# Router and sampling-offset weights stored at their own width, with products that wide, in a fused two-layer decoder

## The diff under test

The two weight tensors become 128 x 8 and 128 x 80, the products stream 8 and 80 columns in place of 128, each sequence's product still beginning 128 columns after the one before. Two memsets go, and with them the wait of the two loads for the zeroed tensors; the counts of that semaphore become 9 and 4. VectorE's reads are the same. Tensors placed behind the two in SBUF lie 480 and then 672 bytes lower.

```diff
--- before.py
+++ after.py
@@ -294,10 +294,10 @@
         keys, k_ = packed("keys", NKP)
         keyrow = k_["keyrow"]
         iskey = k_["iskey"]
-        w3_gate = sb("w3_gate", [D, P])
+        w3_gate = sb("w3_gate", [D, NE])
         w3_fc = sb("w3_fc", [D, NE, NF * P])
         w3_proj = sb("w3_proj", [P, NE, NF, D])
-        w5_off = sb("w5_off", [D, P])
+        w5_off = sb("w5_off", [D, HS])
         bias1 = sb("bias1", [P, H, P])
         qscale1 = sb("qscale1", [P, 1])
         qbias1 = sb("qbias1", [P, 1])
@@ -425,7 +425,7 @@
         stored = signal("output_stored", 32, 32)
 
         NLOAD = [0, 0]
-        NZ = 11
+        NZ = 9
         NPREP = 7
         chain = {"x": signal("vector_chain", CHAIN[0]), "y": signal("vector_chain2", CHAIN[1])}
 
@@ -445,9 +445,8 @@
                 load(keys[:, :], a["keys"], w2_loaded, 1)
                 load(w3_fc[:, :, :], a["L0_ffn_fc_w"].rearrange("e d f -> d e f"), w2_loaded, 1)
                 load(w3_proj[:, :, :, :], a["L0_ffn_proj_w"].rearrange("e (c p) d -> p e c d", p=P), w2_loaded, 1)
-                sp.wait_ge(zeroed, NZ)
-                load(w3_gate[:, 0:NE], a["L0_ffn_gate_w"], w2_loaded, 1)
-                load(w5_off[:, 0:HS], a["w5_offT"], w2_loaded, 1)
+                load(w3_gate[:, :], a["L0_ffn_gate_w"], w2_loaded, 1)
+                load(w5_off[:, :], a["w5_offT"], w2_loaded, 1)
 
             load(early[:, :], a["early"], w_loaded, 0)
             load(rows[:, :], a["rows"].broadcast_to([P, rows.shape[1]]), w_loaded, 0)
@@ -585,7 +584,7 @@
                     transpose_x(g, 2, xs)
                 elif step == "gates":
                     pe.wait_ge(em(("xT", 2)), product_read(g, ("xT", 2)))
-                    project_rows(g, "gate", w3_gate[:, :], cols(xT), P)
+                    project_rows(g, "gate", w3_gate[:, :], cols(xT), NE)
                 elif step[0] in ("a1", "a2"):
                     if step == ("a1", 0):
                         pe.wait_ge(em("q1T"), product_read(g, "q1T"))
@@ -673,7 +672,7 @@
                     project_rows(g, "q5", w5_q[:, :], cols(xT2), D)
                 elif step == "off":
                     pe.wait_ge(em("q5T"), product_read(g, "q5T"))
-                    project_rows(g, "off", w5_off[:, :], cols(qT2), P)
+                    project_rows(g, "off", w5_off[:, :], cols(qT2), HS)
                 elif step == "uT":
                     pe.wait_ge(uu_ready.sem, uu_ready.at(g, 1))
                     pe.wait_ge(em("uT"), bank_free(g, "uT"))
@@ -825,10 +824,10 @@
             pool.sem_inc(inputs_used.sem, 1)
             pool.sem_inc(ln_ready.sem, 1)
             pool.sem_inc(stored.sem, 32)
-            for zeros in VM[:, :, :, :], cT[:, :, :], w3_gate[:, :], w5_off[:, :], PT[1][:, :, :], \
+            for zeros in VM[:, :, :, :], cT[:, :, :], PT[1][:, :, :], \
                     zero64[:, :]:
                 pool.memset(zeros, 0.0).then_inc(zeroed, 1)
-            pool.wait_ge(zeroed, 6)
+            pool.wait_ge(zeroed, 4)
             for slot in range(2):
                 for half in range(2):
                     area1 = VM[:, slot, half, :]
```

## The computation

```python
# layer 0, mixture of 8 experts, the top 2 kept
gates = jax.nn.softmax(xt @ gate_w, axis=-1)            # gate_w: 128 x 8
top_v, top_i = jax.lax.top_k(gates, K)
top_v = top_v / jnp.sum(top_v, axis=-1, keepdims=True)
h = jax.nn.gelu(jnp.einsum('nd,edf->enf', xt, fc_w), approximate=False)
eo = jnp.einsum('enf,efd->end', h, proj_w)
...
# layer 1, deformable cross attention: 16 heads x 5 sampled places
Qp = jnp.einsum('bqd,ed->bqe', q, Wq) + bq
off = jnp.einsum('bqd,ed->bqe', Qp, Woff) + boff         # Woff: 80 x 128
...
loc_x = jnp.mod(ref + off + loc, sign_lens[:, None, None, None])
```

## The kernel as it stood

| | before |
|---|---|
| time, median of 3 | 1824.08 us (1823.22 to 1830.75) |
| profiled execution, its own time | 1822.03 us |
| span of the profile | 1820.2 us |
| TensorE matmul (PE) busy | 1565.7 us, 86% |
| TensorE weight load (PEld) busy, overlaps PE | 1213.0 us, 67% |
| VectorE (DVE) busy | 1419.8 us, 78% |
| ScalarE (ACT) busy | 684.2 us, 38% |
| GpSimd (POOL) busy | 641.7 us, 35% |

### Profiler output for the unedited kernel

The page is one execution under the profiler, slowest core; times in us unless marked ns, Lnnn a source line. Parts: engine busy times, 40 slices in busy tenths (PEclk is TensorE's granted clock), DMA queues, the critical chain, the costliest instruction groups (busy, mean ns, idle before and its releaser), DMA issues. The chain is left out here.

```text
span 1820.2 us, 38533 instructions
## 1 busy us (share of the span) xinstructions
PE 1565.7 (86%) x15488; PEld 1213.0 (67%) x15488; DVE 1419.8 (78%) x3223; ACT 684.2 (38%) x1381; POOL 641.7 (35%) x914
## 2 busy tenths in 40 slices
PE   6789979999889979899799997899798997998363
PEld 4567668667677668676687666776687765866252
DVE  4543889779896898878897798968988788976595
ACT  3443434435334443434344353343434343442100
POOL 8300743127430544107431264305441073410050
PEclk9889979999789988999799998999888998999656
DMA  6000022000310013000220003100031002200040
GB/s 216 1 1 1 1 71 78 1 16 1 93 57 1 16 29 93 29 11 7 75 75 1 16 1 93 57 1 16 22 100 29 1 16 66 76 9 7 21 128 6
DMA packets 27558, 69.94 MB, mean 38 GB/s; under 512 B 3160, under 2 KB 14456, under 8 KB 27000
## 3 DMA queue, kind: packets, MB, share of 16 engines
q1 hardware_dynamic: 27384, 67.49, 12.6%
HBM read 64.73 MB, written 2.75 MB: 37 GB/s over the span
## 5 line engine op out<-in xcount | busy, mean ns | idle before, releaser
L494 PE MATMUL ps<-pt,VM 96*128 96x128 f32 (+1 forms) x2048 | 278.2, 282 | 4.1 <-issue 4.1
L877 POOL TENSOR_TENSOR KM<-kT,early 128x512 f32<-128x512 f32 (+1 forms) x256 | 229.5, 904 | 106.8 <-PE ps L494 100.5
L494 PEld LDWEIGHTS ps<-pt,VM 96*128 96x128 f32 (+1 forms) x2048 | 256.0, 197 | 8.0 <-issue 6.9
L494 PEld LDWEIGHTS ps<-tab,hit 80*128 80x128 bf16 x7680 | 212.8, 99 | 58.1 <-issue 22.0
L494 PEld LDWEIGHTS ps<-w_proj,hT 128*128 128x128 f32 x2048 | 236.9, 192 | 20.2 <-issue 19.6
L494 PE MATMUL ps<-KM,qT 128*128 128x308 f32 (+1 forms) x512 | 238.3, 560 | 4.6 <-POOL KM L877 2.1
L494 PE MATMUL ps<-tab,hit 80*128 80x32 bf16 x7680 | 215.5, 181 | 28.7 <-DVE hit L1305 14.6
L785 ACT ACTIVATE hT<-ps 128x512 f32<-128x512 f32 x256 | 152.9, 597 | 230.8 <-PE ps L494 230.2
L494 PE MATMUL ps<-xT,w_fc 128*128 128x512 f32 x512 | 239.6, 609 | 0.1
L494 PE MATMUL ps<-w_proj,hT 128*128 128x128 f32 x2048 | 237.7, 275 | 0.0
L930 POOL TENSOR_TENSOR scratch<-scratch 128x160 f32<-128x160 f32 x256 | 148.3, 602 | 213.6 <-DVE scratch L1212 212.0
(11 more groups left out here) (161 smaller groups left out, 2243.2 us busy)
## 6 DMA issues: line engine op xcount, KB each, us to landing
hit<-u_rows SPq DMA_DIRECT2D x128, 400.0 KB, 3.7
xin<-in_x_dram SPq DMA_DIRECT2D x8, 256.0 KB, 3.1
w_fc<-in_L_ffn_fc_w_dram SPq DMA_DIRECT2D x1, 2048.0 KB, 18.9
out_dram<-xs SPq DMA_DIRECT2D x16, 128.0 KB, 1.9
late<-in_late_dram SPq DMA_DIRECT2D x1, 1453.0 KB, 12.0
ctxin<-in_ctx_dram SPq DMA_DIRECT2D x8, 154.0 KB
hT<-in_mask_BxS_if_dram SPq DMA_DIRECT2D x1, 1232.0 KB, 12.8
bias<-in_c_bias_dram SPq DMA_DIRECT2D x1, 1024.0 KB, 8.9
```

The source lines that it names most:

```text
L494: return pe.matmul(o, lhsT, rhs, start=start, stop=stop)
L877: pool.tensor_tensor(KM[:, i % 4, :, 0:nk], spread_rows(kT[:, b * nk:(b + 1) * nk], HC), headmask[:, c * HC:(c + 1) * HC].unsqueeze(2).bro ...
```

## Forecast, written ahead of the run

It took TensorE to bound the gates' stretch, with VectorE's gate chain waiting; 1.5 us from the gates plus at most half of 0.8 us from the offsets summed to 1.9 us, giving 1822 us, range 1815 to 1828.

## On the chip

New time over old: 1.0048, so close to no change.

| | before | after |
|---|---|---|
| time, median of 13 each | 1823.64 us (1822.48 to 1830.75) | 1834.21 us (1830.12 to 1837.21) |
| ratio, 95% interval | | 1.0048 (1.0037 to 1.0060) |
| span of the profile | 1820.2 us | 1834.0 us |
| PE busy | 1565.7 us | 1581.4 us |
| DVE / ACT / POOL busy | 1419.8 / 684.2 / 641.7 us | 1420.3 / 683.8 / 644.4 us |

The change costs 0.48%, 10.6 us. The profiled executions lie 13.8 us apart in their spans. TensorE grew by 15.7 us of busy time, though fewer columns are streamed.

A forecast was written before the change was run, and what follows sets the result against it.

The forecast's parts named there:

- the clock rises at its own moment: TensorE at the gates: the clock's return has its own timing, so work behind starts earlier at the low clock.
- a third of a small gain: Gates' products: about a third of the 1.6 to 2.4 us saved returns, leaving 1.5 us on the chain.
- the 1.6 to 2.4 us: Gates' products at half clock: narrowing saves 0.2 to 0.3 us a group over eight groups.
- the 1.5 us: Gain left on the chain from the gates' products after about a third of 1.6 to 2.4 us returns.
- 1824.08 us less 6 us: Faster case: loads don't set the pace, gates halve; with the offsets about 6 us passed on at best, 1817 us.
- the 0.5% that was held likeliest: Whole kernel: a time within 0.5% of before, chance 0.87.
- The loads set the pace: Gates' and offsets' records: each further weight load adds about 0.11 us at full clock, so narrowing saves little.
- some 0.2 us at the lower clock: Gates' products at half clock: narrowing saves 0.2 to 0.3 us a group.
- The memsets were worth nothing: Two memsets of 0.21 us, done before the first tokens land: removing them saves nothing.
- The slower case: Tensors behind the weights move, engines interleave otherwise: DMA or VectorE work costs 8 x 1.2 us, 1833 us; chance 0.06.

## Afterwards

### Why the prediction was wrong

It said 1822 us, a gain of 1.9 us; the change cost 10.6 us (1823.64 to 1834.21 us, ratio 1.0048).

**The main cause.** TensorE stands at its lower clock (0.50, 1.2 GHz) when the gates' products begin: it has waited some 3.5 us for a layer norm, and made the transposes of the tokens and one head's sampled products since. With 128 columns streamed behind each weight load it returned to 2.4 GHz 1.0 to 1.5 us after the first of them in five of the seven groups that have both layers beside each other, and after 4.3 us in two. With 8 columns it returned 4.9 to 8.3 us after it in all seven. The tables' and experts' products behind the gates then ran at half rate: the tables' first four records took 2.00 us in place of 1.03, and all of the experts' first layers 248.1 us in place of 239.6. The stage of gates and experts took 592.9 us over the seven groups in place of 577.9, 15.0 us more, where the profiles' spans differ by 13.8.

**That it is the clock, and not what moves with it.** Four things bear on it. First, the kernel before shows it untouched: in its groups with the clock back after 1.0 to 1.5 us the stage took 82.1 to 82.4 us, in the two with 4.3 us it took 83.5 us, and the one group of the changed kernel with an earlier return than the rest, 4.9 us, took 83.5 us too. At the full 8.3 us it took 85.1 us, and the stage's time at the lower clock rose from 6.4 to 13.8 us, (85.1 - 82.1) / 7.4 = 0.41 us lost for each. Second, the narrow products alone, with tensors, clears and loads as before, gave 1832.2 us (ratio 1.0039, 1.0024 to 1.0054), and the offsets' narrow products alone 1824.78 us (0.9998), so neither memory nor the offsets did it. Third, the narrow kernel with the tables' products moved ahead of the gates' took 1825.87 us, ratio 0.9994 (0.9979 to 1.0009): its clock came back during the tables' products in five of seven groups, and those stages took 82.7 to 83.0 us with gates of 8 columns; the two with a late clock took 84.5 to 84.6 us. Fourth, it isn't only that the groups began at other places. Groups can be compared whose clock had fallen equally long before the gates' first product, behind the same wait and the same work: 8.76 us before it the clock was back after 1.5 us with 128 columns, 8.74 us before it after 8.3 us with 8; 8.97 us before it after 1.3 us with 128 columns and after 4.7 us with 64; 5.83 us before it after 1.0 us with 128 and after 7.8 us with 8 and 120 in turn.

**The step that failed** is the one that said the clock rises at its own moment, whatever the products carry. From it the prediction gave back a third of a small gain, where the change moved that moment by up to 7.4 us. It had the row that warned: the granted clock was 0.54 over the gates' stretch and 1.00 right behind it, so the clock returned while just those columns streamed. The Trainium skill, in TensorE: Matmul & The Clock Gate, section "What's actually happening", says that the clock gate follows how busy the array has been of late; the runs agree in so far as work of the same place and length, TensorE shown as busy for all of it, got its clock back early with 128 columns behind a load and late with 8 (ratio 1.0048). The busy time that the profile shows doesn't tell it: TensorE was busy for all of 8.30 us at a granted clock of 0.50.

Smaller slips stand beside it. Two thirds of the 1.6 to 2.4 us are 1.1 to 1.6 us, so the 1.5 us was near the upper end, and 1824.08 us less 6 us is 1818 us and not 1817. The 0.48% still lies within the 0.5% that was held likeliest, which is no merit: the change went the other way, and the time lies outside the 1815 to 1828 us.

**What held.** The loads set the pace. Eight gate records of 8 columns took 1.85 us at the lower clock and 0.95 us at the higher one; at 64 columns they took 1.95 us, at 128 between 1.59 us, part of it at the higher clock, and 2.05 to 2.08 us, all at the lower. So narrow records do save some 0.2 us at the lower clock, as forecast. At the lower clock a record followed the last after (1.85 - 0.361) / 7 = 0.213 us, while the array streams 8 columns. The Trainium skill, in the same page, section "LDWEIGHTS (loading the stationary operand)", prices a load by its columns over 1.2 GHz, which makes an estimate of 107 ns for 128; the trace agrees at the higher clock, where two float32 loads in a row took 0.30 us and one 0.19 us, and shows twice that at the lower clock. The offsets' records fell from 9.2 to 8.8 us, 0.4 us in all, and none of it reached the end. The memsets were worth nothing, as said.

**The slower case** was named with a chance of 0.06 and 1833 us, near the measured time, but for another reason: 480 and 672 bytes by which tensors moved. With the addresses of before and narrow products the loss remained, so that mechanism isn't at work. The right time there was chance.

**What stays open.** The width isn't all that decides when the clock returns; where a group starts counts too. In the kernel before, the same work got the clock back after 1.0 us where it had fallen 5.86 to 5.87 us before the gates' first product, and after 4.3 us where it had fallen 5.94 to 5.95 us before it. The Trainium skill, in TensorE: Matmul & The Clock Gate, section "What's actually happening", says that the moment depends on where the first matmul falls in a window that runs by itself; the trace agrees with these two times. The place also bears on why, with the tables' products first, the wide kernel (1833.54 us) lost to the narrow one (1825.87 us): at like places the wide one still got its clock sooner, 2.2 us after the gates' first product against 5.7 us, but in five of seven groups of the narrow one it was back before the gates' products began, in the wide one in one of seven. That covers 4.4 of the 8.6 us between their spans. What sets those places, and whether they are the same in every execution, isn't shown: each kernel was traced once, and the kernel before took 1820.74 to 1835.62 us when measured beside these two.

Nor is it shown what about a narrow stream holds the clock back. With a stream of 120 columns added behind each gates' product of 8, as many columns in all as before, it came back after 7.6 to 8.1 us, and the kernel took 1839.35 us. In the runs with the gates first, 9 of 14 groups with 128 columns (before, and with only the offsets narrow) got the clock within 1.5 us, and none of 28 with 64 columns, with 8, or with 8 and 120 in turn. And the moment at the gates doesn't give the whole time: with gates of 64 columns the clock was back after 4.6 to 4.7 us, yet the kernel took 1834.62 us; 6.2 us of the 12.5 us between the profiles' spans lie in the stages of gates and experts, and 8.2 us more in the self-attention stages behind, where the clock fell once more, while the remaining stages took 2 us less.

### What to carry to other kernels

Columns of zeros behind a weight load are nearly free when the load sets the pace (here 0.2 us for eight records at the lower clock), and where TensorE has just waited they can be what brings its clock back: read the granted clock in windows of a few us around each such place before thinning out products there. The price of a change to TensorE's work is then in the stretch behind it, which the change doesn't touch. It is worth trying to put the products with the widest streams first after a wait, with a run of the wide and of the narrow form: that move took the narrow kernel here from 0.48% above the kernel before to level with it (ratio 0.9994), but the wide one to 0.33% above it, since the place of a group in time counts too. To tell the two apart, compare groups whose clock fell equally long before. A late return can also go with a later fall of the clock, so compare all stages.

### What the runs showed of the hardware

- TensorE shown as busy in 3.50 of 3.50 us and in 4.70 of 4.70 us behind it stayed at 1.2 GHz through both stretches (granted 0.50) when the first eight weight loads were each followed by 8 columns; busy time in the profile doesn't tell whether the clock returns.
- As many columns as before, spread over twice the loads (8 and 120 in turn), didn't bring the clock back early: 7.6 to 8.1 us, 1839.35 us in all.
- With the same products of 128 columns, a start later by 0.07 to 0.09 us, counted from the clock's last fall, put its return off from 1.0 to 4.3 us after the gates' first product.
- With 64 columns the clock returned after 4.6 to 4.7 us in all of the seven groups, and the six self-attention stages behind took 67.2 us each, where before four of them took 65.2 us and two 67.1 us: a late clock at one place went with another short fall some 80 us later. In the changed kernel that holds for three of the six groups only.
